# Two image layers on eight cores: layer 1 packed on three rows, branch store by channel, tap loads by partition, counting shared with GpSimd

## What was changed

- The taps come as one load with one row for each of the 128 partitions (the host repeats the three rows), in place of three loads that each repeat one row over every third partition. The small column taps, the images' second halves and the zero rows of d go out on ScalarE's and GpSimd's queues.
- Of the five operations that count ranks in a step, the tie mask (now a select) and the sum are made by GpSimd, a step later.
- The branch result t is laid out by channel: each of its stores writes 128 elements (512 bytes) at a place; attention reads it with one DMA for a tile in place of twelve.
- Layer 1 holds the 64 upper channels once for keys and once for values in the two halves of one tile, so a chunk has three rows of 512 instead of four, and 17, 25 instead of 22, 30 products of 512 columns in os and wb. In wf, gate, norm, projection and residual run on pairs of chunks (the upper channels of the two chunks share a row), with 17 products a pair instead of 18, and the mean's square and its subtraction come one step after the sums.

```diff
         @block.sync
         def _(sp):
-            for p in range(3):
-                sp.dma_start(tw[p:128:3, :, :].rearrange("p m i -> p (m i)"),
-                             bass.AP(turned_w.tensor, p * 9 * (2 * C + VC), [[0, len(range(p, 128, 3))], [1, 9 * (2 * C + VC)]])).then_inc(
-                                 taps_loaded, 16)
-            taps = dww[2 * C:2 * C + NV * VC].rearrange("(g p) a d y x -> p (a g) (d y x)", p=VC)[:, :, 9:18]
-            for p in (0, VC):
-                sp.dma_start(wv[p:p + VC, :, :], taps).then_inc(v_taps, 16)
+            sp.dma_start(tw[:, :, :].rearrange("p m i -> p (m i)"), turned_w).then_inc(taps_loaded, 16)
+            for h in range(2):
+                load(sp, h, (0,))
             sp.wait_ge(padded, 2)
-            for at in (0, PAD_IMG - ROW):
-                sp.dma_start(d[at:at + ROW].rearrange("(p n) -> p n", p=128), zero).then_inc(zeroed, 16)
-            for h in range(2):
-                load(sp, h)
             sp.wait_ge(zeroed, 32)
             for h in range(2):
                 load_v(sp, h)
...
             nc.gpsimd.memset(mask[:, :], 1.0).then_inc(masked, 1)
             nc.gpsimd.memset(zero, 0.0).then_inc(padded, 1)
+            pool.wait_ge(padded, 1)
+            for at in (0, PAD_IMG - ROW):
+                pool.dma_start(d[at:at + ROW].rearrange("(p n) -> p n", p=128), zero).then_inc(zeroed, 16)
...
+            load(act, 0, (1,))
+            taps = dww[2 * C:2 * C + NV * VC].rearrange("(g p) a d y x -> p (a g) (d y x)", p=VC)[:, :, 9:18]
+            for p in (0, VC):
+                act.dma_start(wv[p:p + VC, :, :], taps).then_inc(v_taps, 16)
+            load(act, 1, (1,))
             act.wait_ge(v_taps, 32)
+            act.wait_ge(padded, 2)
             act.wait_ge(zeroed, 32)
...
-            dve.wait_ge(v_taps, 32)
             dve.wait_ge(masked, 3)
-            dve.wait_ge(taps_loaded, 48)
+            dve.wait_ge(taps_loaded, 16)
             build_group(dve, 0)
             build_group(dve, 1)
+            dve.wait_ge(v_taps, 32)
...
+            def combine(i):
+                pool.wait_ge(compared, i + 1)
+                last = nc.gpsimd.affine_select(out=eq[:, i % 2], in_=eq[:, i % 2], compare_op=ALU.is_gt, fill=0.0, base=RJ * i,
+                                               pattern=[[0, 2], [1, RJ], [-1, CPG]], channel_multiplier=0)
+                last.then_inc(tied, 1)
+                pool.wait_ge(tied, i + 1)
+                nc.gpsimd.tensor_tensor(gt[:, i % 2], gt[:, i % 2], eq[:, i % 2], ALU.add).then_inc(joined, 1)
             for i in range(2, NB):
+                if i % 2 == 0:
+                    combine(i // 2 - 1)
                 pool.wait_ge(turned, 2 * (i - 1))
                 pool.wait_ge(handed, 2 * (i - 1))
                 load(pool, i, slice(0, NW), POOL_PIECES, u_loaded[i % 2])
+            combine(NS - 1)
...
                         hand_on(2 * s + HANDED[q][0], HANDED[q][1])
                 act.wait_ge(added, CQ * (s + 1))
-                act.dma_start(t[s], xt[:, s % 2, :, :].rearrange("p q n -> p (q n)")).then_inc(stored[s % 2], 16)
+                for b in range(2):
...
                                                    xp[:, b, k, :, :].rearrange("p s c -> p c s"))
                     last.then_inc(turned, 1)
-            def order(i):
+            def compare(i):
                 js = slice(RJ * i, RJ * i + RJ)
                 ai = a[:, :, :].rearrange("p g (a k) -> p g a k", a=1).to_broadcast([RP, 2, RJ, CPG])
                 aj = a[:, :, js].rearrange("p g (j a) -> p g j a", a=1).to_broadcast([RP, 2, RJ, CPG])
-                tj = tri[0:RP, js, :].rearrange("p (a j) k -> p a j k", a=1).to_broadcast([RP, 2, RJ, CPG])
-                dve.wait_ge(consts, 4)
-                wait(dve, cmp, 5 * i)
-                nc.vector.tensor_tensor(gt[:, :, :, :], ai, aj, ALU.is_gt).then_inc(cmp, 1)
-                nc.vector.tensor_tensor(eq[:, :, :, :], ai, aj, ALU.is_equal).then_inc(cmp, 1)
-                dve.wait_ge(cmp, 5 * i + 2)
-                nc.vector.tensor_tensor(eq[:, :, :, :], eq[:, :, :, :], tj, ALU.mult).then_inc(cmp, 1)
-                dve.wait_ge(cmp, 5 * i + 3)
-                nc.vector.tensor_tensor(gt[:, :, :, :], gt[:, :, :, :], eq[:, :, :, :], ALU.add).then_inc(cmp, 1)
-                dve.wait_ge(cmp, 5 * i + 4)
-                nc.vector.tensor_reduce(rank[:, :, js], gt[:, :, :, :], AX.X, ALU.add).then_inc(cmp, 1)
+                nc.vector.tensor_tensor(gt[:, i % 2], ai, aj, ALU.is_gt)
+                nc.vector.tensor_tensor(eq[:, i % 2], ai, aj, ALU.is_equal).then_inc(compared, 1)
+            def count_up(i):
...
+                    count_up(s - 1)
+                if s + 1 < NS:
+                    wait(dve, ranked, s)
+                    compare(s + 1)
                 turn(2 * s + 1)
                 if s == 0:
                     dve.wait_ge(flagged, 1)
-                order(s)
+            count_up(NS - 1)
...
+        tv = t.rearrange("s b (m p r) w -> s b p m (r w)", m=2, p=HALF)
...
             def load_branch(j):
-                b0, b1 = divmod(j, 2)
-                for q in range(NLT):
-                    m, p = divmod(16 * q, HALF)
-                    act.dma_start(tt[p:p + 16, j % NI, m, :].rearrange("p (r w) -> p r w", w=W), tv[b0, b1, q]).then_inc(t_loaded[j % NI], 16)
+                act.dma_start(tt[:, j % NI], tv[j // 2, j % 2]).then_inc(t_loaded[j % NI], 16)
...
+    mm = nc.tensor.matmul
+    mm(out, parts[:, 0, 0, at], xs[:, 0], start=start, stop=False, skip_group_check=True)
+    mm(out, parts[:, 0, 0, at], xs[:, 2], start=False, stop=False, skip_group_check=True)
+    mm(out, parts[:, 1, 0, at], xs[:, 0], start=False, stop=False, skip_group_check=True)
+    if more:
+        mm(out, more[0], more[1], start=False, stop=False, skip_group_check=True)
+    mm(out, parts[:, 0, 1, at], xs[:, 1], start=False, stop=False, skip_group_check=True)
+    return mm(out, parts[:, 1, 1, at], xs[:, 1], start=False, stop=stop, skip_group_check=True)
...
+    nc.vector.tensor_scalar(slots[:, 0:2], src[:, 0:2], factor[:, 0:1], None, ALU.mult)
+    nc.vector.tensor_scalar(slots[:, 2:3], src[:, 2:3], factor[:, 1:2], None, ALU.mult).then_inc(carried, 1)
     dve.wait_ge(carried, m + 1)
...
+    nc.vector.scalar_tensor_tensor(dn[:, 0:2], fb[:, 0:2], eu[:, 0, :], sums[:, 0:2], ALU.mult, ALU.add)
+    return nc.vector.scalar_tensor_tensor(dn[:, 2], fb[:, 2], eu[:, 1, :], sums[:, 2], ALU.mult, ALU.add)
...
                 pe.wait_ge(beside, n + 1)
-                if n >= 2:
-                    pe.wait_ge(e_done, n - 1)
-                split_product(nc, [ps[h][o][:, :] for o in range(2)], pk, xs[:, n % NX], (decr, drr[:, n, :])).then_inc(k_done, 1)
-                if n >= 2:
-                    pe.wait_ge(p_done, n - 1)
-                split_product(nc, [ps[h][2 + o][:, :] for o in range(2)], pv, xs[:, n % NX]).then_inc(v_done, 1)
+                x, far = xs[:, n % NX], drr[:, n, :]
+                wait(pe, e_done, n - 2)
+                wait(pe, p_done, n - 2)
+                split_product(nc, ku[n % 3][:, 0, :], pkv, KEY, x, more=(decr[:, 0:LO], far))
+                split_product(nc, ku[n % 3][:, 1, :], pkv, UPPER, x, more=(decr[:, LO:2 * LO], far)).then_inc(k_done, 1)
+                wait(pe, p_done, n - 1)
+                split_product(nc, vl[n % 2][:, :], pkv, VALUE, x).then_inc(v_done, 1)
...
+                        pool.wait_ge(y_stored[c % 2], 32 * (c // 2))
+                    nc.gpsimd.tensor_tensor(yb[:, c % 2, 0, :], dn[:, c % 2, 1, :], rc[:, c % 2, 0, :], ALU.mult).then_inc(y_lower, 1)
+                    pool.wait_ge(y_lower, c + 1)
+                    pool.wait_ge(low, min(n + 1, NCH))
+                    nc.gpsimd.tensor_tensor(yb[SECOND, c % 2, 1, :], dn[SECOND, c % 2, 2, :], rc[SECOND, c % 2, 1, :],
+                                            ALU.mult).then_inc(y_done, 1)
+                    pool.wait_ge(y_done, c + 1)
         @block.tensor
...
-                    wait(pe, b_done, c)
-                    split_product(nc, [kp[:, o, :] for o in range(2)], pk, xs[:, c % NX]).then_inc(k_done, 1)
+                    wait(pe, b_done, c - 1)
+                    wait(pe, bv_done, c - 1)
...
-                    split_product(nc, [vp[:, o, :] for o in range(2)], pv, xs[:, c % NX]).then_inc(v_done, 1)
+                    split_product(nc, vl[:, :], pkv, VALUE, xs[:, c % NX]).then_inc(v_done, 1)
                     if c == 0:
                         pe.wait_ge(scaled, 4)
                         pe.wait_ge(biased, 1)
-                    wait(pe, tg_done, c - 1)
-                    split_product(nc, [rp[c % 2][:, o, :] for o in range(2)], pr, xs[:, c % NX]).then_inc(r_done, 1)
+                    wait(pe, tg_done, c // 2)
+                    split_product(nc, rl[c % 2][:, :], pr, RES, xs[:, c % NX])
+                    split_product(nc, ru[:, :], pr, INTO_FIRST if c % 2 else INTO_SECOND, xs[:, c % NX],
...
```

(123 more changed lines are left out.)

521 lines of the change are left out of this document (266 added, 255 removed).

## The computation

```python
# layer 0, on group-normed x
qkv = conv3d(einsum('bchw,oc->bohw', x, qkv_w), qkv_dw_w, groups=3 * c, pad=1)       # 3x3 taps by channel
f9 = einsum('bgnc,og->bonc', f_all(qkv), fc_w) + fc_b
out_conv = conv3d(f_conv(f9), dep_w, groups=cpg, pad=1) + dep_b                       # the branch
attn = einsum('bhcn,bhdn->bhcd', l2norm(q), l2norm(k)) * temperature
ranks = argsort(argsort(-attn)); attn = softmax(where(ranks < dynamic_k, attn, -inf)) # ranks by counting
x = x + proj(attn @ v) + out_conv
# layer 1, on group-normed x, 192 channels, 16384 tokens
k, v, r = xs @ Wk.T, xs @ Wv.T, xs @ Wr.T
x_bi = 0.5 * (wkv_scan(w, u, k, v) + flip(wkv_scan(w, u, flip(k), flip(v))))
h = layernorm(sigmoid(r) * x_bi) * ln_g + ln_b                                        # over channels
x = x + h @ Wo.T
```

## Where the time went without the edit

| what | value |
|---|---|
| median of 3 runs | 2106.0 us (2103.6 to 2116.42) |
| the profiled execution: its time | 2108.77 us |
| its span on the slowest core (core 2) | 2106.7 us |
| busy: PE, DVE, ACT, POOL | 74%, 75%, 42%, 21% |
| start of dw, bc, ap | 511.7, 998.5, 1256.3 us |
| start of os, wb, wf | 1480.5, 1590.7, 1840.8 us |
| a chunk in os, wb, wf | 5.05, 14.2, 14.1 us |
| DMA of the whole span | 359.80 MB, 171 GB/s; 24650 of 259724 packets under 512 B, 189967 under 2 KB |

### One profiled run, no edit

How to read it: one execution, slowest core, us unless ns; L and a number is a source line. 1 busy time by engine, 2 the same in 40 slices (tenths; PEclk the granted TensorE clock), 3 DMA queues, 4 the chain that set the end, 5 groups by cost and what they waited for, 6 DMA issues and landing times. The chain is left out here.

```text
span 2106.7 us, 25148 instructions; the slowest of 8 cores (2068.7 to 2106.7 us)
## 1 busy us (share of the span) xinstructions
PE 1549.7 (74%) x9380; PEld 1061.1 (50%) x9380; DVE 1590.0 (75%) x1642; ACT 892.4 (42%) x1773; POOL 437.2 (21%) x296
## 2 busy tenths in 40 slices
PE   0888899996099898987466657474595767328989
PEld 0455577774099898987433332121484545202222
DVE  6888855552199999995699944467585999879994
ACT  1677744441067475642344420000222555545452
POOL 1566612120000000000422200000532564401220
PEclk9999899998599999999588888777797787657677
DMA  8555535553277768584999939998324433264541
GB/s 287 182 177 182 163 126 179 180 179 139 78 195 193 187 164 207 164 222 107 180 220 240 242 112 227 261 243 211 94 79 130 148 136 126 111 221 141 188 149 58
DMA packets 259724, 359.80 MB, mean 171 GB/s; under 512 B 24650, under 2 KB 189967, under 8 KB 254351
## 3 DMA queue, kind: packets, MB, share of 16 engines
q1 hardware_dynamic: 160467, 259.61, 41.9%
q10 hardware_dynamic: 86592, 54.54, 9.8%
q0 software_dynamic: 12544, 44.05, 7.8%
HBM read 225.35 MB, written 132.79 MB: 170 GB/s over the span
## 5 line engine op out<-in xcount | busy, mean ns | idle before, releaser
L740 PE MATMUL dw_p<-dw_it,dw_tt 128*128 128x128 f32 x2688 | 312.6, 280 | 91.9 <-DVE dw_tt L634 71.0
L740 PEld LDWEIGHTS dw_p<-dw_it,dw_tt 128*128 128x128 f32 x2688 | 310.4, 197 | 94.6 <-issue 71.8
L634 DVE TENSOR_TENSOR dw_tt<-dw_mask,dw_tw 128x6192 f32<-128x6192 f32 x28 | 216.8, 7745 | 64.0 <-DMA dw_wv<-in_qkv_dw_w 62.7
L228 POOL TENSOR_TENSOR np_xs<-np_xt,np_xs 128x1024 fp32r<-128x1024 f32 x64 | 171.0, 2676 | 295.8 <-ACT np_xs L350 169.7
L1061 PE MATMUL bc_p<-bc_z,bc_wc 128*32 128x256 f32 x2304 | 143.0, 414 | 65.9 <-DVE bc_z L1102 65.9
L848 DVE SCALAR_TENSOR_TENSOR dw_vo<-dw_vi,dw_wv,dw_vo 128x1024 f32<-128x1024 f32 x128 | 183.8, 1443 | 3.2
L1102 DVE STREAM_TRANSPOSE bc_z<-bc_xp 128x1536 f32<-128x1536 f32 x64 | 180.3, 2889 | 0.4 <-DMA bc_xp<-d 0.2
L1237 PE MATMUL ap_p<-ap_vt,ap_pw 96*96 96x512 f32 x256 | 127.7, 663 | 65.9 <-DVE ap_xo L1299 62.8
L1061 PEld LDWEIGHTS bc_p<-bc_z,bc_wc 128*32 128x32 f32 x2304 | 78.9, 119 | 130.1 <-DVE bc_z L1102 62.8
L800 ACT ACTIVATE dw_junk<-dw_ot 128x128 f32<-128x128 f32 x384 | 136.0, 444 | 10.9 <-ACT dw_ot L791 10.9
L400 DVE BATCH_NORM_STATS2 np_bn<-np_xt 128x6 f32<-128x512 f32 x192 | 119.9, 679 | 19.0 <-DMA np_xt<-in_x_tiles 19.0
(11 more groups left out here) (365 smaller groups left out, 3580.5 us busy)
## 6 DMA issues: line engine op xcount, KB each, us to landing
np_xt<-in_x_tiles SPq DMA_DIRECT2D x64, 768.0 KB, 5.1
u<-np_ut SPq DMA_DIRECT2D x32, 1024.0 KB, 4.4
dw_it<-u SPq DMA_DIRECT2D x56, 512.0 KB, 7.6
d<-dw_ot ACTq DMA_DIRECT2D x28, 1024.0 KB, 9.1
bb_d<-wb_bb SPq DMA_DIRECT2D x16, 1024.0 KB, 4.0
wf_bb<-bb_d SPq DMA_DIRECT2D x16, 1024.0 KB, 6.0
bc_xp<-d SPq DMA_DIRECT2D x100, 144.0 KB, 8.4
bc_xp<-d POOLq DMA_DIRECT2D x48, 288.0 KB, 7.3
```

Source lines behind the costliest of these rows:

```text
L228: nc.gpsimd.tensor_tensor(xs[:, n % NS, 1, 0:3:2, :], tile_of(n)[:, 0:3:2, :], plain(xs[:, n % NS, 0, 0:3:2, :]), ALU.subtract).then_inc(l ...
L634: nc.vector.tensor_tensor(tt[:, n % NT, :, :].rearrange("p m (y i) -> p m y i", i=3), mask[:, :].rearrange("p (a y i) -> p a y i", a=1, i= ...
L740: last = mm(po[k % NBANK][:, c * W:(c + 1) * W], tt[:, n % NT, 3 * at + dx, 0:H], it[:, n % 2, at, dx:dx + W], start=dx == 0, stop=dx == 2 ...
```

## Forecast, written ahead of the run

Each of the six changed stages was given its own limit (VectorE, TensorE or DMA). Savings of 36 + 30 + 30 + 12 + 12 = 120 us off 2106 were stated as 1984 us, range 1930 to 2035.

## Timing with the edit

New time over old: 0.9432, so faster.

The changed kernel takes 1988.91 us (median of 4 runs, 1984.84 to 1993.86) against 2111.21 us of the kernel before on the same chip: ratio 0.9432, 95% interval 0.9399 to 0.9466. The medians here and in the experiments are of all executions, while the ratios leave out the slow ones, some per cent longer and as a rule with the cores of one die at a lower granted clock (here one of the four of the kernel before, at 2144.89 us; the median of the other three is 2106.0). The profiled execution's span is 1990.0 us on its slowest core.

What follows compares the result with a forecast made beforehand.

Steps and rivals of the forecast that it cites:

- the dear packets: 512-byte packets move from attention, bound by DMA, to the branch stage's writes: 30 us saved in attention, none in the branch stage.
- VectorE's work in the backward pass: VectorE sets the backward pass's pace; scan 1.1 us and bonus 1.2 us shorter, less small operations: 30 us over 16 chunks.
- the pace of the other half's state: Layer 1's outer state: 5 of 22 products per chunk of 5 us go, until VectorE binds; 12 us saved.
- the full TensorE of the forward pass: Forward pass: TensorE is as full as VectorE, so only half of VectorE's 40 us counts; 12 us after 8 taken back.
- the tap load: Start of the depthwise stage: taps loaded whole for all partitions let groups be built some 36 us earlier; 36 us saved.
- The depthwise term: Depthwise stage: whole taps, and column taps on ScalarE's queue, end VectorE's idle wait earlier; 36 us saved.
- The strongest case on the other side: Branch stage bound by 512-byte writes, loads held up by GpSimd, waits in layer 1's chunks: 2135 us; chance of slower 0.02.
- the forward term: Forward pass: half of VectorE's 40 us, less 8 us for a tail that works in pairs; 12 us saved.

## Looking back

### Why the prediction was right, and which of its steps were not

The forecast was 1984 us (1930 to 2035) from 2106; the kernel takes 1988.91 us, 5.7% less than the 2111.21 us of the kernel before beside it. The total came out; four of its steps did not (the dear packets, VectorE's work in the backward pass, the pace of the other half's state, the full TensorE of the forward pass), and the size of a fifth, the tap load, was low. Its terms sum to 120 us, which from 2106 makes 1986 us and not the 1984 that it states, a slip of 2 us that decides nothing.

**The main cause is the tap load at the start of the depthwise stage.** The kernel before fetched the taps in three loads of every third partition, 43, 43 and 42 of them. Outside short bursts the DMA engines' mean share was 0.05 to 0.06, one engine of sixteen, at 23 to 27 GB/s, and VectorE, with TensorE behind it, stood idle for 62.70 us. With nothing but this load made one of 128 partitions, the kernel ran at 0.9759 of its time and the stage took 435.2 us instead of 480.0: 44.8 of the 111.7 us by which the cores' mean span fell, the largest single share (layer 1 on three rows gave 30.4, the branch result by channel 26.9, and 9.6 are left for the counting). With three loads of every third partition that read distinct rows the ratio was 1.0002, so it is not the repeated row. Nor is it the stride or the number of loads, for the load of 42 rows was quick. Three windows of the kernel before (stretch, length, busy time of PE, PEld, DVE, ACT and POOL, clock, DMA share, GB/s), of which the second has this load:

```profile
514.00:524.00 10.00, 0.00 (x0) 0.00 (x0) 0.00 (x0) 0.00 (x0) 0.00 (x0) 0.50 0.05 23
524.00:528.00 4.00, 0.00 (x0) 0.00 (x0) 0.00 (x0) 0.00 (x0) 0.00 (x0) 0.50 0.54 181
552.00:562.00 10.00, 0.00 (x0) 0.00 (x0) 0.00 (x0) 0.00 (x0) 0.00 (x0) 0.50 0.06 27
```

In the second 45 of the 128 rows of taps land, 14 of them under way at a time; the other 83, nearly the two loads of 43, land one by one, 0.60 us each, 50 us in all. So the cost is in the loads of 43 partitions. The Trainium skill, "DMA: Bandwidth & Descriptors", section "Why a DMA increments its semaphore by 16 and not by 1", states that a transfer uses the largest number of engines up to 16 that divides the size of the slowest dimension on both of its sides, so that 127 partitions land on one. By that rule 43 partitions use one engine as well, 42 use fourteen and 128 use sixteen. The trace agrees: 0.06 for the loads of 43, 14 packets at a time for that of 42, and a share of 0.78 and 1.00 in the first two stretches of 10 us with the single load of 128.

**The depthwise term was 36 us, and measured 44.7.** The mechanism that was named, taps that are loaded whole and land earlier, was right; the size was a fifth too low, for VectorE's wait fell by 48.2 us (62.70 to 14.46) and nearly all of it was kept. The move of the column taps to another queue, named beside it, gave nothing that shows: with it the stage takes 433.9 us, without it 435.2. The wait's label in the profile, the column taps, named what stood behind the slow loads in the queue.

**The branch stage and attention: 0 and 30 us, measured 9.8 and 26.0.** The step that failed is that the dear 512-byte packets only move from attention's reads to the branch stage's writes, so that they would eat what sharing the rank counting with GpSimd gives. With the layout by channel alone attention fell by 27.5 us and the branch stage rose by 0.6: 24832 packets of 512 bytes written cost 44.0 us of the engines' time, as 1152 packets for the same 12.58 MB had, whereas reading them as 27648 packets had cost 62.7 us, and as 3328 packets 46.9. In this kernel many small pieces were dear to read back and not to write (the read also went from twelve loads a tile to one, and no run separates the two). The branch stage kept its VectorE gain, since VectorE and not the DMA set its pace: in the changed kernel VectorE waits 1.6 us in all for the DMA among 64 transposes, and the five operations of 775 ns a step became three of about 750, 13 us less. That this is the 9.8 us is inferred from the difference; no run changed the counting alone.

**The backward pass: 30 us, measured 15.0.** The prediction took the scan and the bonus (the operation that weighs the current token and adds the scanned sums) to shrink with their rows, by 1.1 and 1.2 us a chunk, and gave some 7 us of that back for small operations. The scan did shrink (4493 to 3424 ns, 1.07 us a chunk, 17 us in all). Two terms failed. The bonus went from 4.63 to 3.77 us a chunk, 0.86 and not 1.2 us. And the small operations took back some 13 us in place of 7: VectorE's busy time fell by 17.1 us in the scan and 12.6 in the bonus, but in the whole stage only from 221.18 to 204.90, 16 us, because carrying a chunk's end over rose from 2.5 to 6.9 us, rounding the input from 11.8 to 15.3, and copying the maximum, 2.4 us, is new. Both the bonus and the rounding are long where GpSimd multiplies beside them. VectorE, then GpSimd, at the start of the backward pass of the changed kernel:

```profile
1549.46 1.28 DVE L1455 SCALAR_TENSOR_TENSOR wb_dn<-wb_fb,keep_eu,wb_sums 128x1024 f32<-128x1024 f32 x1
1550.66 0.75 DVE L1456 SCALAR_TENSOR_TENSOR wb_dn<-wb_fb,keep_eu,wb_sums 128x512 f32<-128x512 f32 x1
...
1560.13 2.14 DVE L1455 SCALAR_TENSOR_TENSOR wb_dn<-wb_fb,keep_eu,wb_sums 128x1024 f32<-128x1024 f32 x1
1562.19 1.75 DVE L1456 SCALAR_TENSOR_TENSOR wb_dn<-wb_fb,keep_eu,wb_sums 128x512 f32<-128x512 f32 x1
```
```profile
1559.37 1.82 POOL L1769 TENSOR_TENSOR wb_yb<-wb_dn,wb_rc 128x512 f32<-128x512 f32 x1 [5.49 <-ACT wb_rc L1841]
1561.27 2.13 POOL L1772 TENSOR_TENSOR wb_yb<-wb_dn,wb_rc 64x512 f32<-64x512 f32 x1
```

In the first chunk no product of GpSimd runs beside the bonus and it takes 1.28 and 0.75 us, as in the forward pass (1285 and 746 ns in the mean); in the other fifteen one does, and it takes 2.10 to 2.14 and 1.75 to 1.79. With GpSimd's two products a chunk cut to 8 of 512 columns the backward pass fell from 235.3 to 205.1 us. GpSimd's work was not made smaller by packing (one product of 4031 ns became two of 2031 and 1949), and what it costs the bonus hardly shrank: against the forward pass, 2.07 us a chunk before (twice 2317 less 1282 ns) and 1.74 after. The Trainium skill, "SBUF — State Buffer", section "Who interferes with whom", states that a VectorE instruction with two inputs in SBUF contends with a GpSimd instruction that reads SBUF. The bonus has two such inputs, and for it the trace agrees, by the times above. The scan has two as well, and no cost shows in it: it takes 3.42 us in all sixteen chunks, though in fifteen a product of GpSimd runs beside 0.7 to 2.8 us of it.

**The state of the other half: 12 us, measured 3.2.** The prediction let TensorE, which lost 5 of 22 products a chunk, and after it VectorE set the pace, and that step failed. GpSimd's round set it: GpSimd gathers a pair of chunks, waits for the landing, and makes two products before it may gather again. The timeline of GpSimd in the changed kernel:

```profile
1449.88 2.54 POOL L1535 TENSOR_TENSOR os_xs<-os_xg,os_xs 128x512 fp32r<-128x512 f32 x2 [4.41 <-DMA os_xg<-x,os_idx]
1453.16 1.41 POOL L1407 DMA_INDIRECT os_xg<-x,os_idx  x1 [0.75 <-POOL os_xs L1535]
1454.85 1.05 POOL L1407 DMA_INDIRECT os_xg<-x,os_idx  x1 [0.27 <-issue]
1460.41 2.51 POOL L1535 TENSOR_TENSOR os_xs<-os_xg,os_xs 128x512 fp32r<-128x512 f32 x2 [4.52 <-DMA os_xg<-x,os_idx]
```

This round takes 10.5 us, and six rounds in a row 10.3 in the mean; in the kernel before six took 10.5 in the mean (one of them from 1521.68 to 1532.24 us of its trace), and TensorE's two chunks of 5.05 us filled nearly the same time. So the 5 products less took 13 us off TensorE's busy time in the stage (84.8 to 71.5), opened a wait of 15.2 us for GpSimd's product, and moved the end by little. This is read from the traces alone; no run took the round away.

**The forward pass: 12 us, measured 12.3, for another reason.** VectorE's 40 us went as counted (215.83 to 176.79 us busy in the stage). The step that failed is that TensorE is full there, so that half of VectorE's gain is lost: the trace has 300 matmul records before and 288 after, but their busy time fell from 207.60 to 143.30 us and the stage's mean granted clock rose from 0.69 to 0.78 (0.71 to 0.78 in the mean of the eight cores; idle stretches show its low level of 1.2 GHz as 0.50, its high level of 2.4 GHz is 1.00). Most of its matmuls took 0.73 to 0.92 us each before and 0.59 to 0.64 after, so what looked full was in large part slow matmuls. What kept the gain down was a new wait. In every second step ScalarE stands before the square of the means, which TensorE makes only after a whole pair's projection, and VectorE's quotient needs an inverse that ScalarE has queued behind it. ScalarE and VectorE in the changed kernel:

```profile
1857.16 0.19 ACT L2096 ACTIVATE wf_fac<-wf_diff 128x4 f32<-128x4 f32 x1
1863.68 1.02 ACT L2126 ACTIVATE wf_msq<-wf_pm 128x1024 f32<-128x1024 f32 x1 [6.33 <-PE wf_pm L2033]
1864.60 1.14 ACT L2105 ACTIVATE wf_fb<-wf_bb,wf_fac 128x1024 f32<-128x1024 f32 x1
1865.64 0.71 ACT L2106 ACTIVATE wf_fb<-wf_bb,wf_fac 128x512 f32<-128x512 f32 x1
1866.26 0.62 ACT L2112 ACTIVATE wf_rc<-wf_dn 128x512 f32<-128x512 f32 x1
```
```profile
1862.45 0.74 DVE L1456 SCALAR_TENSOR_TENSOR wf_dn<-wf_fb,keep_eu,wf_sums 128x512 f32<-128x512 f32 x1
...
1868.73 0.69 DVE L2236 TENSOR_TENSOR wf_yf<-wf_dn,wf_rc 128x512 f32<-128x512 f32 x1 [3.35 <-ACT wf_rc L2116]
```

The bonus is done at 1863.19, its inverse begins at 1866.26, and VectorE waits 3.35 us; over the stage such waits come to 28.5 us, where they were 1.2 in the kernel before. TensorE is in this chain, though not full: of the pair at 1852.33 us the chain that ended last has 7.88 us of projection and 3.45 of means before ScalarE goes on. Why the clock rose, and what another order on ScalarE would give, was not tried. The statistics put one step later are part of this order, and no run separates them.

The strongest case on the other side, 2135 us, needed the 512-byte writes to bind the branch stage, GpSimd's new work to hold up its loads, and new waits in every chunk of layer 1; the branch stage got shorter instead, and of such waits only the one in the forward pass shows. The misses (9 and 10 us too low in the depthwise and branch stages, 4, 9 and 15 too high in attention, state and backward pass) nearly cancel, and the forward term came out because a limit that was not there stood in for a wait that was not named. So the total owes much of its closeness to luck.

### What to carry to other kernels

When a load is slow, read the DMA share of an otherwise empty stretch: 0.06 is one engine of sixteen, and the number of partitions in the load is the first thing to look at (43 went on one engine here, 42 and 128 did not); the wait's label names what landed last, not what was slow. A term for fewer elements on VectorE needs a row of the same operation at a time when GpSimd is quiet, since what GpSimd's own work costs VectorE does not shrink with VectorE's, and the small operations that a new layout brings have to be counted one by one. Before a stage's pace is put down to an engine because it is busy, compare the period of every engine's round, and the mean time of one instruction, with the chunk's.

### What the runs showed of the hardware

- Taking a load of the same megabytes from 43, 43 and 42 partitions to 128 took the wait behind it from 61.32 us (distinct rows) or 62.70 us (repeated rows) to 15.35 us. Of the three loads, 83 rows landed one by one at 0.60 us each and 45 within 4 us, 14 at a time.
- Writes to memory in pieces of 512 bytes cost the DMA engines as much as writes of the same megabytes in larger pieces, 44.0 us for 12.58 MB; reads of 512 bytes cost 62.7 us and reads of 4 KB runs 46.9.
- GpSimd's two products of a chunk, 2031 and 1949 ns, cost VectorE 1.5 us a chunk in the bonus alone, and the stage 30.2 us of 235.3. The scan beside them takes 3.42 us with or without a product of GpSimd.
